# Moving VectorE's weight copies and owner reads inside a pair of expert blocks, and products of ones before the last sum

## The diff under test

In VectorE's loop, a pair's order was: bias and gate of the even block, bias and gate of the odd block, with the owners of the block two further on read behind each bias, and then all four copies for the next pair. Now all four owners are read behind the even bias, one copy for the next even block stands before the even gate and one behind it, and the two copies for the next odd block stand behind the odd gate. ScalarE makes the diagonal gates in the last turn of the loop rather than in the first, and TensorE waits for them. Ahead of the last sums TensorE does 32 products of ones, whose result is not used.

```diff
+KEEP_WARM = 32
...
+            for _ in range(KEEP_WARM):
+                nc.tensor.matmul(ps_turn[0][:, 0:P], ones[:], ones[:], start=True, stop=True)
+            pe.wait_ge(gates_hi_done, 2)
             for m, t in enumerate(SUMMED):
                 pe.wait_ge(y_in[t], 16)
...
-                if j == 0:
+                if j == NB:
                     for m, t in enumerate(SUMMED):
                         for n in range(TOP):
                             at = (TOP - 1 - n) * B + t
-                            nc.scalar.activation(gate_diag[:, m, n], ident[:], ACT.Copy, scale=gate_f[:, at:at + 1])
+                            last = nc.scalar.activation(gate_diag[:, m, n], ident[:], ACT.Copy, scale=gate_f[:, at:at + 1])
+                    last.then_inc(gates_hi_done, 1)
...
-            def copy_w12(b):
-                for q in range(2):
+            def copy_w12(b, some=range(2)):
+                for q in some:
                     last = V.tensor_copy(w12_b[b % 2][q][:], ew12_s[:, owners[b][q]])
-                last.then_inc(w_copied, 1)
+                if 1 in some:
+                    last.then_inc(w_copied, 1)
...
-                for b in (j, j + 1):
-                    if b < NB:
-                        add_bias(b)
-                        if b + 2 < NB:
-                            owners.append(owners_of(b + 2))
-                        gate_b(b)
-                for b in (j + 2, j + 3):
-                    if b < NB:
-                        copy_w12(b)
+                if j < NB:
+                    add_bias(j)
+                    if j + 2 < NB:
+                        owners += [owners_of(j + 2), owners_of(j + 3)]
+                        copy_w12(j + 2, range(0, 1))
+                    gate_b(j)
+                    if j + 2 < NB:
+                        copy_w12(j + 2, range(1, 2))
+                    add_bias(j + 1)
+                    gate_b(j + 1)
+                    if j + 3 < NB:
+                        copy_w12(j + 3)
```

## The computation

```python
x = x + tanh(g_xattn) * xattn(layernorm(x), ctx, mask, ...)      # 8 x 128 tokens, D = 512, 32 heads of 128
x = x + tanh(g_ffn) * ffn(layernorm(x), ...)

def ffn(xt):                                   # 1024 tokens
    scores = softmax(xt @ router_w + router_b) + router_bias     # 16 experts in 4 groups
    gate = top-2 experts out of the best 2 groups, weighted by scores
    for w1, b1, w2, b2, w3, b3, ge in experts:
        h = silu(xt @ w1 + b1) * (xt @ w2 + b2)                  # 512 -> 128
        y += ge[:, None] * (h @ w3 + b3)                         # 128 -> 512
    return y + silu(xt @ sw1 + sb1) * (xt @ sw2 + sb2) @ sw3 + sb3
```

## Baseline

| what | value |
|---|---|
| median of 3 runs | 941.61 us (941.15 to 944.88) |
| the profiled execution's own time | 944.42 us |
| its span in the trace | 942.1 us |
| TensorE matmul busy | 917.4 us, 97% |
| VectorE busy | 679.7 us, 72% |
| ScalarE busy | 414.0 us, 44% |
| GpSimd busy | 265.7 us, 28% |
| chain that ended last | PE 68%, DVE 7%, DMA 3%, issue 2%, DVEq 1% |

### Its profile

The page is one execution under the profiler, slowest core; times in us unless marked ns, Lnnn a source line. Parts: engine busy times, 40 slices in busy tenths (PEclk is TensorE's granted clock), DMA queues, the critical chain, the costliest instruction groups (busy, mean ns, idle before and its releaser), DMA issues.

```text
span 942.1 us, 14826 instructions
## 1 busy us (share of the span) xinstructions
PE 917.4 (97%) x5283; PEld 753.4 (80%) x5283; DVE 679.7 (72%) x1132; ACT 414.0 (44%) x1004; POOL 265.7 (28%) x244
## 2 busy tenths in 40 slices
PE   9999999999999999999999999999999999998994
PEld 7888888888888788888888989889889887774541
DVE  5977889666666855644768787787878778786874
ACT  6334454333332432312655464554545525336862
POOL 1353434434343044002212232222322103035531
PEclk9999999999999999999999999999999999999997
DMA  7667453545455645457848646465563409475537
GB/s 256 217 210 241 148 188 135 195 139 187 149 180 177 197 160 204 154 192 276 316 152 299 207 166 229 136 237 185 188 229 110 168 1 364 158 242 162 180 113 276
DMA packets 68887, 181.87 MB, mean 193 GB/s; under 512 B 7151, under 2 KB 14175, under 8 KB 67408
## 3 DMA queue, kind: packets, MB, share of 16 engines
q1 hardware_dynamic: 63776, 170.61, 52.0%
q0 software_dynamic: 3248, 9.52, 3.2%
q10 hardware_dynamic: 1792, 0.80, 0.3%
HBM read 122.10 MB, written 59.86 MB: 193 GB/s over the span
## 4 chain that ended last, share of the span: by engine, by line
PE 68%; DVE 7%; DMA 3%; issue 2%; DVEq 1%; POOL 1%; ACT 1%; SPq 0%; ACTq 0%; POOLq 0%
PE ps_job L884 7%; PE ps_job L886 7%; PE ps_job L885 7%; PE ps_attn L1100 6%; PE ps_score L1072 6%; PE ps_turn L1086 3%; PE ps_score L944 1%; PE ps_attn L946 1%; PE ps_score L946 1%; PE ps_score L945 1%; PE ps_attn L945 1%; PE ps_attn L944 1%; DVE w_b L2233 1%; DVEq L2243 1%; PE ps_score L1012 1%
## 5 line engine op out<-in xcount | busy, mean ns | idle before, releaser
L809 POOL TENSOR_TENSOR score_bias<-mask_bias,pos_bias 128x1024 f32<-128x1024 f32 x32 | 77.8, 2430 | 291.5 <-DVE probs L1972 183.7
L1420 ACT ACTIVATE probs<-probs,neg_max 128x128 f32<-128x128 f32 x256 | 99.5, 392 | 95.7 <-DVE neg_max L1975 95.7
L770 POOL TENSOR_TENSOR w_sum<-w_raw 128x256 f32<-128x256 f32 x30 | 23.6, 788 | 175.3 <-PE ps_score L946 74.9
L1100 PE MATMUL ps_attn<-pT,v_s 128*128 128x128 f32 x512 | 62.7, 276 | 0.4 <-ACT pT L1410 0.2
L1072 PE MATMUL ps_score<-kq_s 128*128 128x128 f32 x512 | 62.4, 275 | 0.0
L1100 PEld LDWEIGHTS ps_attn<-pT,v_s 128*128 128x128 f32 x512 | 59.8, 192 | 1.0 <-ACT pT L1410 0.7
L1072 PEld LDWEIGHTS ps_score<-kq_s 128*128 128x128 f32 x512 | 59.8, 192 | 0.2
L1999 DVE TENSOR_TENSOR acc<-ps_job,acc 128x512 f32<-128x512 f32 x56 | 37.9, 685 | 29.6 <-PE ps_job L886 29.6
L1410 ACT ACTIVATE w_hi<-w_raw 128x768 fp32r<-128x768 f32 (+3 forms) x38 | 31.3, 823 | 61.3 <-PE ps_attn L946 25.4
L1410 ACT ACTIVATE w_hi<-w_sum 128x1024 fp32r<-128x1024 f32 x30 | 31.8, 1061 | 56.5 <-POOL w_sum L775 56.5
L1410 ACT ACTIVATE pT<-ps_turn 128x512 f32<-128x512 f32 x64 | 34.5, 592 | 45.6 <-PE ps_turn L1086 45.6
(11 more groups left out here) (484 smaller groups left out, 2644.8 us busy)
## 6 DMA issues: line engine op xcount, KB each, us to landing
kq<-st SPq DMA_DIRECT2D x32, 1024.0 KB, 4.9
kq_s<-kq SPq DMA_DIRECT2D x64, 512.0 KB, 4.6
v_s<-v_all SPq DMA_DIRECT2D x8, 2048.0 KB, 10.9
w_raw<-wa_dram SPq DMA_DIRECT2D x31, 512.0 KB, 5.7
v_all<-st SPq DMA_DIRECT2D x24, 512.0 KB, 3.7
wo_raw<-wo_dram SPq DMA_DIRECT2D x8, 1024.0 KB, 6.9
ew_s<-ew_dram SPq DMA_DIRECT2D x4, 2048.0 KB, 13.1
v_raw<-wv_dram SPq DMA_DIRECT2D x11, 512.0 KB, 6.5
```

What stands on the lines that cost most here:

```text
L809: nc.gpsimd.tensor_tensor(score_bias[:], mask_bias[:], pos_bias[:, i % 2].unsqueeze(1).broadcast_to([P, B, P]), ALU.add).then_inc(bias_rea ...
L1100: last = nc.tensor.matmul(ps_attn[half][:, cols(b)], v_s[g % 2][:, BH * half + b, cols(j)], pT[:, half, cols(b)], start=True, stop=True)
L1420: last = nc.scalar.activation(probs[i % 2][:, half, b], probs[i % 2][:, half, b], ACT.Exp, bias=neg_max[:, i % 2, half, b:b + 1], accum_ou ...
```

## Timing with the edit

New time over old: 1.0209, so slower.

| | before | changed |
|---|---|---|
| median | 942.38 us (941.15 to 944.88, 4 runs) | 962.65 us (959.08 to 965.28, 4 runs) |
| span of the profiled execution | 942.1 us | 962.7 us |
| TensorE matmul busy | 917.4 us | 934.5 us |
| VectorE busy | 679.7 us | 677.9 us |
| ScalarE busy | 414.0 us | 413.7 us |

The ratio is 1.0209, with a 95% interval of 1.0162 to 1.0256: the change costs some 20 us. VectorE and ScalarE do as much work as before, so their share of it is in waits.

A forecast was written before the change was run, and what follows sets the result against it. VectorE was taken to bound the kernel over the expert blocks, about 7 us a pair. The sum 941.6 + 4 + 1 - 1.5, less something for reads that hide, gave 944.0 us, range 937.5 to 949.5.

The forecast's parts named there:

- no change beyond half a per cent: Whole kernel: time within 0.5% of before, chance 0.53; slower by over 0.5% had 0.32, faster 0.15.
- +4: Expert loop: 0.5 us more in each of eight pairs, from longer VectorE idle time, in us.
- +1: First pair of the loop: about 1 us more, as nothing there hides the owner reads.
- -1.5: Kernel's end: about 1.5 us saved by products of ones, VectorE's last sums and their store then setting the end.
- the last 1.1 us: Owner reads: some would hide after all, lowering the sum to 944.0 us.
- What a read costs: VectorE's queue: an owner read starts every 0.62 us, so four take about 2.4 us.
- two of the four would hide behind the copies of the third weights: Behind the even bias: two reads hid behind these copies before; about 1.5 us of idle time expected now.
- a pair grows by the sum of VectorE's idle times, +0.5 us: Each pair: VectorE idles 1.9 us instead of some 1.2 to 1.4, taken as 0.5 us longer.
- the tail would bring 1.5 us: Kernel's end: 32 products of ones fill TensorE's idle gap, saving about 2.7 us there, about 1.5 at the end.
- the late diagonal gates delay nothing that counts: Kernel's end: diagonal gates made late on ScalarE hold up nothing that matters; no time charged.
- The strongest way to the other side: Expert loop: reads run ahead during copies, 0.35 us a pair gained, 937 us with the tail; over 0.5% faster had 0.15.

## Afterwards

### Why the prediction was wrong

The sum came out on the right side (944.0 us on 941.6), but no change beyond half a per cent was held the likeliest, and the size was far off: 949.5 us was the upper bound, 962.65 us was measured. The forecast's own terms (+4, +1, -1.5 on 941.6) add up to 945.1 us; the last 1.1 us were taken off for reads that would hide after all, and with all four reads behind the even bias none did.

The main cause: the change puts four reads of owner numbers between the even block's bias and the weight copy that needs them, in a chain in which nothing overlaps. With the reads moved ahead of that bias and all else as in the change, the kernel took 939.74 us instead of 962.65.

- **What a read costs: right.** One was taken as 0.6 us from reads that started 0.62 us apart, four as 2.4 us. The wait in front of the copy is 2.2 to 2.7 us, 19.4 us in eight pairs. (The first pair, priced at 1 us, cost 0.5 us.)
- **That two of the four would hide behind the copies of the third weights: wrong.** That left 1.5 us of wait; 2.4 us were measured. The two had hidden before because VectorE came late to the even bias, with copies queued up while the queue read ahead. The change takes two copies from in front of that bias: VectorE now arrives there before TensorE's product in seven of eight pairs (before, only in the first) and has nothing queued, and the reads, which come behind the bias in program order, begin only with it. (VectorE's 8.4 us of waiting for that product are mostly the half clock's: 7.2 us in four pairs, 0 to 0.2 us where the clock was full.) When the reads were put ahead of the bias, they ran beside the copies and the copy followed the bias at once. The Trainium skill, "Advanced Engine Details and Errata", section "Sequencer Loop", describes this: an instruction for the engine is pushed into a queue, while a control instruction is carried out by the sequencer itself. The trace agrees: reads of 0.31 us lie among copies that VectorE had not yet finished.
- **That a pair grows by the sum of VectorE's idle times, +0.5 us: wrong; this is the step that failed.** ScalarE's third copy was named as late, but given no price. It closes a loop: bias, reads, copies, odd bias, silu, third copy (1.05 us), TensorE's product (1.97 us), next bias, 8.5 us long. At full clock a pair takes 8.63 us instead of the 7.26 of before, +11 us in eight pairs. (The 7.26 holds one pair of 8.69 us at a mean clock of 0.80; the other seven took 7.05.) The lateness of the odd bias behind two copies is not itself the cost: it is still there in the kernel of 939.74 us, whose pair takes 6.74 us. With two of the four reads put behind the odd bias, the loop is short enough that TensorE's products set the pace for most of the time: the pair takes 7.0 us and the kernel 945.43 us.
- **TensorE's clock in the loop: not foreseen.** TensorE now idles 1.27 and 0.60 us in a pair, and in a pair whose mean granted clock was 0.83 the next product ran at 0.50, that is 1.2 GHz, for some 3 us: 3.6 us for what takes 1.97 at 2.4 GHz. Filling the two waits with products of ones, reads untouched, gave a granted clock of 1.00 and 958.09 us, so some 5 us of the loss are the clock's (4.6 by medians whose runs touch, 6.6 in the loops of the two traces). The changed kernel itself spanned 956.6 to 963.0 us in four executions, at mean clocks from 0.994 down to 0.986. The Trainium skill, "TensorE: Matmul & The Clock Gate", section "What's actually happening", says that the throttled state is the default and that activity releases it; by that rule the fillers had to win the time back, and the trace agrees.
- **That the tail would bring 1.5 us, and that the late diagonal gates delay nothing that counts: wrong.** The products of ones do their work: the two products with `y_back` for tile 6 take 1.88 us instead of 3.78. But in the changed kernel they start 10.5 us behind the first read of `y_back` instead of 8.0, because the diagonal gates, 1.26 us on ScalarE, hold back the last turned hidden rows (TensorE waits 2.35 us for them instead of 1.19) and the products behind that wait run at half speed, 1.06 us instead of 0.59. With the tail's changes alone, where that half speed did not occur, the kernel took 944.1 us beside 943.38 (ratio 0.9999 to 1.0025). There tile 6's store leaves 1.8 us earlier, but VectorE's last sums, which set the end, start 1.1 us later behind the first read (13.0 us instead of 11.9): the forecast took the arrival of their rows as fixed, and they arrive later. Why they do stays open. The DMA engines are at nine tenths or more, some 390 GB/s, for most of the tail with and without these changes; the delay begins before the earlier store leaves, so that store is not its cause; and a packet of instructions falls into this stretch that the kernel before does not have there. None of this was tried by itself.
- **The strongest way to the other side was real.** It was said that the time would be 937 us if the reads ran ahead while VectorE still copies. With the reads ahead of the bias they do, and the kernel took 939.74 us (ratio to before 0.9957, 0.9940 to 0.9974). With the reads there, the new order is 3.6 us faster than the old; the reads behind the bias cost 22.9 us, six times that.

The sum of the loss, in the profiled executions: eight pairs at 8.63 instead of 7.26 us, +11.0; the half clock in the loop, +6.6; ahead of the loop +0.5, and behind its last gate +2.5 (half of it before the first `y_back` read, where TensorE's last product for two blocks took 5.35 us instead of 3.66); together the 20.6 us between 942.1 and 962.7. Open is how the loss divides when the reads are gathered alone, with the copies at the pair's end: that took 950.92 us, 2 us more than was expected of it at most, and the one trace of it is of its fastest execution (945.91 us).

### What to carry to other kernels

In this kernel a register read in an engine's queue was free only where the engine had work queued ahead of it, or where another engine set the pace anyway. Place such a read in front of the wait where the engine stands, not behind the instruction that waits, and look again at every read when a change takes work out from in front of it. Before adding up one engine's idle times, follow the loop through the other engines back to its start: once a loop closes with no overlap, everything in it counts in full, and TensorE's idle time can then also cost its clock.

### What the runs showed of the hardware

- Waits of TensorE of 1.27 and 0.60 us in one pair came before a fall of the granted clock to 0.50 (0.83 on average in the pair from 872.9 us); waits of 1.11 and 0.60 us in another pair of the same execution, from 911.8 us, left it at 1.00. Products of ones in these waits kept it at 1.00 throughout.
- A read of one owner is a load of 0.31 us and register operations of 0.19 us, with gaps between; reads that nothing holds up follow each other every 0.61 to 0.63 us and do not overlap.
- In the tail, 20 us long, making TensorE's first two products with y_back 1.9 us shorter did not bring the end forward, while the transfers ran at about 390 GB/s through 16 of these microseconds.
